# First cross attention: four heads per value step, one exponential over two score banks, maxima through two banks of 512 keys

### What does this kernel compute?

```python
q = _ln((x @ Wq + bq).reshape(b, s1, H, HD), qn_w, qn_b)
kv = jnp.concatenate([y_main @ Wk + bk, y_main @ Wv + bv], axis=-1).reshape(b, s2, H, 2 * HD)
k, v = _ln(kv[..., :HD], kn_w, kn_b), kv[..., HD:]
def _attn(q, k, v):
    s = jnp.einsum('bhqd,bhkd->bhqk', q, k) * SCALE
    p = jax.nn.softmax(s, axis=-1)
    return jnp.einsum('bhqk,bhkd->bhqd', p, v)
ctx = _attn(qT, kT, vT) + _attn(qT, k_dcaT, v_dcaT)
x = x + ctx @ Wo + bo
```

### What does the change do?

A second-pass step now covers all four heads of a group for one tile of keys: four score matmuls into two neighbouring banks, one exponential over 1024 elements, and four value matmuls that are issued one after the other into the four 32-partition parts of `pY`. There are 13 steps per group instead of 26. `pS` has four banks, of which the upper two of six are shared with the key transposes (`pK`), and its lower two with `pM[2:4]`; the first pass uses only banks 0 and 1 of `pM`, 512 keys at a time, so a fill has four parts and VectorE takes maxima of 512, 512, 512 and 49 keys and the DCA one. The maxima of a group are joined by one reduction instead of one per fill. `probs` has two buffers of 1024.

```diff
-        mpart = s.sb("mpart", [P, 2, 2])
-        probs = s.sb("probs", [P, 3, 2 * S])
-        ysb, rden, y1, y2 = s.sb("ysb", [P, 2 * S]), s.sb("rden", [P, 2 * TB * G]), s.sb("y1", [P, TB, G, HD]), s.sb("y2", [P, TB, G, HD])
+        mpart = s.sb("mpart", [P, TB, G, 4])
+        probs = s.sb("probs", [P, 2, 4 * S])
+        ysb, rden, y2 = s.sb("ysb", [P, 2 * S]), s.sb("rden", [P, 2 * TB * G]), s.sb("y2", [P, TB, G, HD])
-        pM, pS = s.ps("pM", [P, 4, 512]), s.ps("pS", [P, 2, 512])
+        pA = s.ps("pA", [P, 6, 512])
+        pM, pS, pK = pA[:, 0:4, :], pA[:, 2:6, :], pA[:, 4:6, :]
...
                                 f = (b * NGR + g) * FILLS + i * TB + t
                                 h = g * G + i
-                                dve.wait_ge(max_a, f + 1)
-                                nc.vector.tensor_reduce(mpart[:, t, 0:1], pM[:, 0:2, :].rearrange("p a n -> p (a n)"), AX.X, ALU.max).then_inc(max_a_free, 1)
-                                dve.wait_ge(max_b, f + 1)
-                                rest = pM[:, 2:4, :].rearrange("p a n -> p (a n)")
-                                nc.vector.tensor_reduce(mpart[:, t, 1:2], rest[:, 0:MAIN - HALF], AX.X, ALU.max)
-                                nc.vector.tensor_reduce(qst[:, t, h, ROWS + 1:KR], rest[:, (KT - 1) * P - HALF + DROW:(KT - 1) * P - HALF + DROW + DCA],
-                                                        AX.X, ALU.max, negate=True).then_inc(max_b_free, 1)
-                                dve.wait_ge(max_b_free, f + 2)
-                                dve.wait_ge(max_a_free, f + 2)
-                                last = nc.vector.tensor_reduce(qst[:, t, h, ROWS:ROWS + 1], mpart[:, t, :], AX.X, ALU.max, negate=True)
-                        last.then_inc(shift_ready, 1)
+                                for part in range(4):
+                                    dve.wait_ge((max_a, max_b)[part % 2], f * 2 + (part // 2 + 1))
+                                    n = min(512, MAIN - part * 512)
+                                    last = nc.vector.tensor_reduce(mpart[:, t, i, part:part + 1], pM[:, part % 2, 0:n], AX.X, ALU.max)
+                                    if part == 3:
+                                        at = (KT - 1) * P - 3 * 512 + DROW
+                                        last = nc.vector.tensor_reduce(qst[:, t, h, ROWS + 1:KR], pM[:, 1, at:at + DCA], AX.X, ALU.max, negate=True)
+                                    last.then_inc((max_a_free, max_b_free)[part % 2], 1)
+
+                        dve.wait_ge(max_b_free, (b * NGR + g + 1) * (2 * FILLS) + 1)
+                        dve.wait_ge(max_a_free, (b * NGR + g + 1) * (2 * FILLS) + 1)
+                        nc.vector.tensor_reduce(qst[:, :, g * G:(g + 1) * G, ROWS], mpart[:, :, :, :], AX.X, ALU.max,
+                                                negate=True).then_inc(shift_ready, 1)
...
-                        for u in range(UNITS):
-                            n = b * (NGR * UNITS) + g * UNITS + u
+                        for kt in range(KT):
+                            n = (b * NGR + g) * KT + kt
                             act.wait_ge(scores_ready, n + 1)
-
-                            if g * UNITS + u >= 3:
-                                act.wait_ge(pv_done, n - 2)
-                            nc.scalar.activation(probs[:, (g * UNITS + u) % 3, :], pS[:, u % 2, :], ACT.Exp, scale=SCALE).then_inc(probs_ready, 1)
-                            if g == NGR - 1 and u == XT_AT:
+                            if g * KT + kt >= 2:
+                                act.wait_ge(pv_done, n - 1)
+                            at = (g * KT + kt) % 2
+                            nc.scalar.activation(probs[:, at, :], pS[:, 2 * at:2 * at + 2, :].rearrange("p a n -> p (a n)"), ACT.Exp,
+                                                 scale=SCALE).then_inc(probs_ready, 1)
+                            if g == NGR - 1 and kt == XT_AT:
                                 x_columns(b + 1)
                         if g + 1 < NGR:
...
-                    def fill(g, f, half):
+                    def fill(g, f, part):
 
                         h, t = g * G + f // TB, f % TB
                         n = (b * NGR + g) * FILLS + f
-                        pe.wait_ge((max_a_free, max_b_free)[half], n + 1)
-                        for a in range(2):
-                            lo = half * HALF + a * 512
-                            w = min(512, (KT - 1) * P + DROW + DCA - lo)
-                            last = pe.matmul(pM[:, 2 * half + a, 0:w], qT0[:, h, t * P:t * P + P], kT[0:ROWS, h, lo:lo + w],
-                                             start=True, stop=True)
-                        last.then_inc((max_a, max_b)[half], 1)
+                        pe.wait_ge((max_a_free, max_b_free)[part % 2], n * 2 + (part // 2 + 1))
+                        w = min(512, (KT - 1) * P + DROW + DCA - part * 512)
+                        pe.matmul(pM[:, part % 2, 0:w], qT0[:, h, t * P:t * P + P], kT[0:ROWS, h, part * 512:part * 512 + w],
+                                  start=True, stop=True).then_inc((max_a, max_b)[part % 2], 1)
 
...
-                    def scores(g, u):
-                        n = b * (NGR * UNITS) + g * UNITS + u
-                        kt = u // 2
-
-                        if g * UNITS + u >= 2:
+                    def scores(g, kt):
+                        n = (b * NGR + g) * KT + kt
+
+                        if g * KT + kt >= 2:
                             pe.wait_ge(probs_ready, n - 1)
-                        for a in range(2):
-                            i = 2 * (u % 2) + a
-                            last = pe.matmul(pS[:, u % 2, a * S:(a + 1) * S], kT[:, g * G + i, kt * P:kt * P + P], qTs[:, g % 2, i, :],
-                                             start=True, stop=True)
+                        for i in range(G):
+                            last = pe.matmul(pS[:, 2 * ((g * KT + kt) % 2) + i // 2, (i % 2) * S:(i % 2 + 1) * S],
+                                             kT[:, g * G + i, kt * P:kt * P + P], qTs[:, g % 2, i, :], start=True, stop=True)
                         last.then_inc(scores_ready, 1)
 
-                    def values(g, u):
-                        n = b * (NGR * UNITS) + g * UNITS + u
-                        kt = u // 2
-                        pe.wait_ge(probs_ready, n + 1)
-                        for a in range(2):
-                            i = 2 * (u % 2) + a
-                            pr = probs[:, (g * UNITS + u) % 3, a * S:(a + 1) * S]
-                            last = pe.matmul(pY[PAD * i:PAD * i + PAD, 0:S], va[:, kt, g * G + i, :], pr,
-                                             start=kt == 0, stop=kt == KT - 1, tile_position=(0, PAD * i))
-                            if kt == KT - 1:
-                                last = pe.matmul(pY[PAD * i:PAD * i + PAD, S:2 * S], va[:, KT, g * G + i, :], pr,
-                                                 start=True, stop=True, tile_position=(0, PAD * i))
+                    def values(g, kt):
+
+                        pe.wait_ge(probs_ready, (b * NGR + g) * KT + kt + 1)
+                        for lo, slot in ((0, kt), (S, KT)) if kt == KT - 1 else ((0, kt),):
+                            for i in range(G):
+                                pr = probs[:, (g * KT + kt) % 2, i * S:(i + 1) * S]
+                                last = pe.matmul(pY[PAD * i:PAD * i + PAD, lo:lo + S], va[:, slot, g * G + i, :], pr,
+                                                 start=slot in (0, KT), stop=slot >= KT - 1, tile_position=(0, PAD * i))
                         last.then_inc(pv_done, 1)
 
                     def outputs(g):
@@ -893,30 +889,36 @@
                         last.then_inc(y_tok, 1)
 
                     for f in range(FILLS):
-                        fill(0, f, 0)
-                        fill(0, f, 1)
+                        for part in range(4):
+                            fill(0, f, part)
                     shifted_queries(0)
                     for g in range(NGR):
                         pe.wait_ge(qs_ready, b * NGR + g + 1)
                         scores(g, 0)
 
                         pe.wait_ge(y_copied, b * NGR + g + 1)
-                        for u in range(1, UNITS):
-                            scores(g, u)
-                            if g + 1 < NGR and u < 3 * FILLS + 1 and u % 3:
-                                fill(g + 1, u // 3, u % 3 - 1)
-                            if g + 1 < NGR and u == UNITS - 1:
+                        for kt in range(KT):
+                            if kt == 1 and g >= 1:
+                                outputs(g - 1)
+                            last_kt = KT - 3
+                            now = range(4 * FILLS * (kt - 1) // last_kt, 4 * FILLS * kt // last_kt) if g + 1 < NGR and 1 <= kt <= last_kt else ()
+                            for m in now[0:1]:
+                                fill(g + 1, m // 4, m % 4)
```

(41 more changed lines are left out.)

### What does the profiler show before the change?

One profiled execution on the slowest core, in us unless ns is written; L12 is line 12 of the kernel. 1 busy time (PEld: TensorE's weight loads), 2 busy tenths in 40 slices (PEclk: granted clock), 3 DMA queues, 4 the chain that ended last, 5 costly groups with the idle time before them and its releaser, 6 DMA issues. The chain is left out here.

```text
span 6471.4 us, 75991 instructions
## 1 busy us (share of the span) xinstructions
PE 4954.5 (77%) x23041; PEld 3059.4 (47%) x23041; DVE 4494.5 (69%) x6758; ACT 2682.0 (41%) x4837; POOL 389.3 (6%) x440
## 2 busy tenths in 40 slices
PE   7857788778877759515878787787877878787788
PEld 4433333333333346302565656656565565656544
DVE  3346665666566442257897989979798897989865
ACT  2314554555455321102545445454544545445400
POOL 0000000000000050220000000000000000000000
PEclk9977898889888879756999999999898998999889
DMA  0000000000000116530000000000000000000000
GB/s 17 0 15 6 6 6 1 6 6 6 1 6 3 72 75 205 151 102 10 0 0 11 0 10 0 5 5 0 10 0 10 0 0 10 0 10 0 0 6 13
DMA packets 81382, 127.66 MB, mean 20 GB/s; under 512 B 13848, under 2 KB 67392, under 8 KB 79808
## 3 DMA queue, kind: packets, MB, share of 16 engines
q1 hardware_dynamic: 71936, 99.79, 4.8%
q0 software_dynamic: 9216, 25.18, 1.1%
HBM read 91.90 MB, written 33.03 MB: 19 GB/s over the span
## 5 line engine op out<-in xcount | busy, mean ns | idle before, releaser
L1997 PE MATMUL xb_pS<-xb_qe,xb_eT 128*128 128x256 f32 x3328 | 881.6, 416 | 6.1 <-ACT xb_sq L1865 6.1
L1897 ACT ACTIVATE xb_sc<-xb_pS,xb_rk 128x256 f32<-128x256 f32 x1536 | 618.9, 476 | 569.3 <-DVE xb_den L1794 456.7
L2017 PE MATMUL xb_pV<-xb_sc,xb_eK 128*128 128x256 f32 x3328 | 837.6, 393 | 10.4 <-ACT xb_sc L1906 6.5
L1997 PEld LDWEIGHTS xb_pS<-xb_qe,xb_eT 128*128 128x128 f32 x3328 | 690.1, 211 | 121.8 <-ACT xb_sq L1865 12.7
L1794 DVE TENSOR_REDUCE xb_den<-xb_sc 128x256 f32<-128x3328 f32 x128 | 744.1, 5814 | 0.0
L2017 PEld LDWEIGHTS xb_pV<-xb_sc,xb_eK 128*128 128x128 f32 x3328 | 621.4, 194 | 119.5 <-ACT xb_sc L1906 42.5
L750 ACT ACTIVATE xa_probs<-xa_pS 128x512 f32<-128x512 f32 x832 | 495.8, 597 | 437.2 <-PE xa_pS L868 437.0
L653 DVE TENSOR_REDUCE xa_mpart<-xa_pM 128x1 f32<-128x1024 f32 x256 | 313.3, 1224 | 316.3 <-PE xa_pM L849 314.1
L879 PE MATMUL xa_pY<-xa_probs,xa_va 128*32 128x256 f32 x3328 | 529.5, 402 | 1.3
L1826 DVE TENSOR_TENSOR xb_sc<-xb_sc,xb_pM 128x1792 f32<-128x1792 f32 (+1 forms) x256 | 471.7, 1884 | 34.1 <-PE xb_pM L2011 30.0
L1906 ACT ACTIVATE xb_sc<-xb_sc 128x1792 f32<-128x1792 f32 (+1 forms) x256 | 407.1, 1591 | 88.9 <-DVE xb_sc L1826 88.6
(11 more groups left out here) (459 smaller groups left out, 7004.0 us busy)
## 6 DMA issues: line engine op xcount, KB each, us to landing
exp_wa<-in_moe_w13T SPq DMA_DIRECT2D x64, 352.0 KB, 3.2
expert_in<-route_zeros SPq DMA_DIRECT2D x4, 2048.0 KB, 13.7
exp_xs<-expert_in SPq DMA_DIRECT2D x64, 128.0 KB, 2.1
exp_wb<-in_moe_w2T SPq DMA_DIRECT2D x64, 128.0 KB, 2.1
expert_out<-exp_yo SPq DMA_DIRECT2D x64, 128.0 KB, 1.9
xb_eT<-in_ctxT SPq DMA_DIRECT2D x8, 800.5 KB, 4.2
xa_eT<-in_ctxT SPq DMA_DIRECT2D x24, 256.0 KB, 2.7
xb_eK<-in_ctx_rows SPq DMA_DIRECT2D x8, 768.0 KB
```

The source lines that it names most:

```text
L1897: ins = nc.scalar.activation(dst, src, ACT.Copy, scale=r)
L1997: last = pe.matmul(pS[:, u % NB, (kt % 2) * S:(kt % 2) * S + S], eT[:, kt * P:kt * P + P], qe[:, par, :], start=True, stop=True)
L2017: last = pe.matmul(pV[:, :], eK[:, kt, :], sc[:, par, kt, :], start=kt == 0, stop=kt == KT - 1)
```

### How long did it take before?

| | |
|---|---|
| median of three runs | 6468.86 us |
| profiled execution, its own time | 6471.41 us |
| its span | 6471.4 us |
| TensorE busy / VectorE / ScalarE | 77% / 69% / 41% |
| second passes of this layer, first to last value matmul | 575.0 to 2200.8 us |
| value matmuls (L879), busy | 529.5 us |
| exponentials (L750), busy | 495.8 us |
| score matmuls (L868), busy | 334.5 us |
| maxima of 1024 (L653), busy | 313.3 us |
| fill matmuls (L849), busy | 301.2 us |

### What did the forecast say?

TensorE's stream was taken to bound the kernel where the change acts, with VectorE becoming the limit in groups with fills. Savings of 24 x 5.4 + 8 x 7.6 = 190 us gave 6280 us, range 6220 to 6350.

### Did it help?

Change in run time: -1.6%.

The changed kernel takes 6355.77 us, the median of four runs (6347.75 to 6361.22), against 6465.31 us for the kernel before in the same session. The ratio is 0.9836 with a 95% interval of 0.9819 to 0.9853: 1.6% faster, about 110 us, where 190 us were forecast. The profiled execution spans 6346.0 us; it is the fastest of its four, and that of the kernel before, 6471.4 us, is the slowest of its four, so differences between the two traces come out some 16 us larger than by the medians.

A forecast was written before the change was run, and what follows sets the result against it.

The forecast's parts named there:

- TensorE bounds the steps, and value products of four heads cost hardly more than those of two: Second-pass steps: value step stays near 0.43 us, 13 instead of 26; group without fills from 22.9 to about 15.3 us.
- One exponential over 1024 elements takes 1.02 us: Exponential of a second-pass step: about 1.02 us over 1024 elements, as the query copy of that size takes.
- With fills VectorE becomes the limit, 1.95 us per key tile: Groups with fills: 2.2 us of maxima per fill; 1.95 us for ten key tiles, 1.2 for three: 23 us, not 28.4.
- The sum had no term for the opening fills of a batch: Opening fills of a batch: no size given; the savings counted only 24 x 5.4 + 8 x 7.6 us for groups.
- The step that failed most: Stage after a batch's last group: no size given; the savings counted only 24 x 5.4 + 8 x 7.6 us for groups.
- The strongest way to slower: Groups with fills: two-bank exchange does not overlap, 0.65 plus 0.45 us per part, about 35 us; kernel near 6565; slower 0.03.

### Why was the prediction right in direction and wrong in size?

The forecast was 190 us less, 6280 us with a range of 6220 to 6350; measured were 110 us less, 6355.8 us. The main cause of the measured 1.6% is that TensorE works on the value products of four heads at once. The eight value records of four heads end in 0.64 us, where the four of two heads took 0.62. With the products of two of the four heads sent to the columns of the other two, all else equal, the kernel took 6510.5 us, 0.9% more than before the change, and its first cross attention 148 us more than with the change, whereas the change had taken off 98. Of the 110 us, 98 are this layer's own; the other 12 lie in layers that the change does not touch, and their cause stays open.

- **TensorE bounds the steps, and value products of four heads cost hardly more than those of two.** Right. It was read from the end of a group in the trace of before, where 16 records of four heads span 1.37 us. A group without fills was to go from 22.9 to 15.3 us, 7.6 less; the last group went from 27.1 to 20.5 us, 6.6 less. Eight of them gave 53 us for 61.
- **One exponential over 1024 elements takes 1.02 us.** Right (1.023), and it matters little: split into two it made the layer 10 us longer, of which only 4.5 lie in the stages of the groups.
- **With fills VectorE becomes the limit, 1.95 us per key tile.** Right in kind, 2.02 us measured. With the maxima over 256 of the 512 keys, groups with fills became 2.6 to 3.0 us shorter. VectorE is not busy throughout, though: it still waits 233 us for fills, those of the openings included, which speaks for the exchange of banks between it and TensorE as the limit. A group was to go from 28.4 to 23 us; between marks (ScalarE's copies of the value sums, one at the end of each group) it went from 32.6 to 28.1 on the average, 4.5 us less for 5.4, in sum 109 us for 130.
- **The sum had no term for the opening fills of a batch, that is, it took them for unchanged.** Wrong. They run with nothing beside them, so the exchange of two banks is bare: VectorE idles 0.50 us before each fill where it idled 0.21, a fill takes 2.79 us instead of 2.35, and a batch 3.05 us more. Eight batches give back 24 us. The granted clock was 0.50 over these fills before and after. With these fills alone put back on four banks, the opening was 2.4 us shorter.
- **The step that failed most: the sum had no term for what follows the last group either.** VectorE prepares the next batch's queries during that group. Before, this chain ended 0.7 us after the copy of the value sums had begun and was hidden. The group lost 6.6 us, the chain did not: from the projection's result on VectorE needs 11.5 us before and after, and that result came 14.4 us into the group where it had come 16.3 us into it, partly because the change issues the transposes and the projection at key tiles 5 and 7 of 13, where they stood at units 5 and 9 of 26 (a unit being two heads and one key tile), which is key tiles 2 and 4. The chain now ends 5.4 us after the copy has begun, and the tail of a batch grew from 5.2 to 9.7 us, 36 us over eight batches. With the preparation started earlier the tail was 5.2 us again in every batch.

Worked out again from the marks of the trace: 109 + 53 - 24 - 36 = 101 us, against 98 us of the layer as a whole; some 3 us were lost outside the marks, in the forming of keys and values. The other 12 us by the medians, 27 by the two traces, were not in the forecast, and as far as the runs show it was luck that they came: in the traces the second cross attention took 24 us less at a granted clock of 0.93 in place of 0.92, and the runs of the kernel before alone differ by as much. Of the some 90 us by which these 101 fall short of the 190, 61 come from an omission, two stages that border on the accelerated one, and 29 from the groups, whose saving was put too high; the mechanism in the groups was right. The strongest way to slower, a bank exchange that does not overlap at all (35 us for a group with fills), did not come: these groups took 27.4 to 29.5 us between marks.

### What carries over to other kernels?

When a stage gets shorter, go through what was hidden beside it: read for each engine when its side chain ends against when the stage ends, since a chain that just ends in time turns into a tail as soon as the stage loses 6.6 us. When the steps of a loop are merged, also look at what is issued "at step 5": with half as many steps it comes later in the stage. Products that use only 32 of TensorE's columns are worth issuing four to different columns at a time, one after the other; the products of the second pair were nearly free here. Judge an edit of 0.5% by the time of its own stage as well as by the total: one that took 39 us off its layer showed nothing in the total until the layers behind it fell differently.

### What did the runs show of the hardware?

- An untouched layer of some 3100 us, the same 9764 matmuls in each kernel, took from 3099.7 to 3151.3 us over the kernels run here. Its granted clock went along: 0.93 at 3100.4, 0.92 at 3112.9 and 3124.8, 0.91 at 3151.3 us, with VectorE's busy time within 3 us. Part of this can be the run and not the kernel: each layer time is from one trace, and the kernel before alone took from 6444.8 to 6473.7 us in 14 runs, at a mean granted clock of 0.879 for the fastest and 0.874 for the slowest. The 24 us between the traces of before and after are no more than that. The 51 us between 3100.4 and 3151.3 are more. Eight tiny instructions ahead of the layer went with 38 us less, and the four runs with them (6313.0 to 6323.0 us) lie clear of the four without (6355.6 to 6364.1). The Trainium skill, "TensorE: Matmul & The Clock Gate", section "What's actually happening", says that the activity window behind the clock runs freely and is not reset by a kernel's start. That would let a small shift in time decide which steps run at 1.2 GHz; no run here shows the window itself.
- Fp32 products of 32 columns: two heads end in 0.62 us, four in 0.64, and four that share columns two by two in 1.06. The Trainium skill, "TensorEngine Tiling (Array Packing)", section "Key Properties", says that different tiles can load weights and multiply in parallel; the trace agrees. Where two heads share a tile, the same eight records take 0.42 us longer.
- Cutting a maximum of 1024 keys from PSUM (1.224 us) into two of 512 (0.688 us each, 1.29 for two in a row) cost VectorE little. The refill of a bank was dearer where nothing covered it: 0.50 us of idle time before each opening fill, at a granted clock of 0.50.
